# First image loaded with seven strips in flight instead of two, four of them ahead of the constants

**Trace summary.** The page is one execution under the profiler, slowest core; times in us unless marked ns, Lnnn a source line. Parts: engine busy times, 40 slices in busy tenths (PEclk is TensorE's granted clock), DMA queues, the critical chain, the costliest instruction groups (busy, mean ns, idle before and its releaser), DMA issues.

```text
span 2736.4 us, 106560 instructions
## 1 busy us (share of the span) xinstructions
PE 2521.7 (92%) x43050; PEld 2019.7 (74%) x43050; DVE 2186.2 (80%) x4859; ACT 2134.5 (78%) x3977; POOL 1380.4 (50%) x1378
## 2 busy tenths in 40 slices
PE   2888888888888998899799999999999999999999
PEld 1666666666666666698688888888888888888887
DVE  4888888888888888667778887888878888788885
ACT  2777677767776777566688988889888898888987
POOL 1555455545554555466345545545455454544544
PEclk9999999999999999899899999999999999999999
DMA  4222122212221111244201110111101111000000
GB/s 140 70 73 74 57 89 67 74 57 89 74 67 51 48 54 54 81 137 123 80 31 41 37 41 31 41 41 37 41 31 41 40 38 41 31 28 18 19 21 21
DMA packets 55794, 152.17 MB, mean 56 GB/s; under 512 B 6608, under 2 KB 20944, under 8 KB 55632
## 3 DMA queue, kind: packets, MB, share of 16 engines
q1 hardware_dynamic: 55632, 149.93, 17.2%
HBM read 98.52 MB, written 51.38 MB: 55 GB/s over the span
## 4 chain that ended last, share of the span: by engine, by line
PE 72%; DVE 18%; issue 4%; ACT 2%; POOL 2%; DMA 1%; DVEq 0%; SPq 0%; POOLq 0%; ACTq 0%
PE bank L1282 14%; PE bank L1283 14%; PE bank L1284 14%; PE bank L1535 12%; DVE mx L967 7%; PE bank L1437 6%; PE bank L1336 4%; DVE vx L960 3%; PE bank L1299 2%; ACT prob L672 2%; DVE gst L1012 1%; PE bank L1347 1%; DVE xc L953 1%; PE bank L1450 1%; POOL lnrs L514 1%
## 5 line engine op out<-in xcount | busy, mean ns | idle before, releaser
L608 POOL TENSOR_TENSOR hl<-hf,hh 128x448 fp32r<-128x448 f32 x448 | 516.8, 1154 | 661.3 <-ACT hh L818 661.3
L1172 DVE SCALAR_TENSOR_TENSOR bank<-oring,dw,bank 128x448 f32<-128x448 f32 x896 | 614.5, 686 | 20.1
L1535 PE MATMUL bank<-hw,w 128*128 128x448 f32 x896 | 390.7, 537 | 0.0
L815 ACT ACTIVATE hf<-bank,fc1b 128x448 f32<-128x448 f32 x448 | 282.1, 630 | 135.1 <-PE bank L1284 135.1
L1282 PE MATMUL bank<-t1h,w_hi 128*128 128x448 f32 x896 | 369.4, 412 | 5.4 <-DVE t1l L1189 5.4
L1283 PE MATMUL bank<-t1h,w_lo 128*128 128x448 f32 x896 | 330.3, 369 | 0.0
L1284 PE MATMUL bank<-t1l,w_hi 128*128 128x448 f32 x896 | 330.0, 368 | 0.0
L818 ACT ACTIVATE hh<-hf 128x448 fp32r<-128x448 f32 x448 | 259.6, 579 | 14.2
L809 ACT ACTIVATE hw<-bank,fc1b 128x448 f32<-128x448 f32 x448 | 265.8, 617 | 0.4 <-PE bank L1284 0.4
L967 DVE TENSOR_REDUCE mx<-bank 128x8 bf16<-128x512 f32 x448 | 248.2, 616 | 10.2 <-PE bank L1316 7.4
L520 POOL TENSOR_TENSOR xn_lo<-xn,xn_hi 128x512 fp32r<-128x512 f32 x112 | 128.7, 1149 | 251.1 <-ACT xn_hi L649 251.1
(11 more groups left out here) (164 smaller groups left out, 6586.0 us busy)
## 6 DMA issues: line engine op xcount, KB each, us to landing
ximg<-x SPq DMA_DIRECT2D x112, 448.0 KB, 3.4
ximg<-x_in SPq DMA_DIRECT2D x56, 448.0 KB, 3.5
x<-ximg SPq DMA_DIRECT2D x56, 448.0 KB, 2.5
y_out<-yb SPq DMA_DIRECT2D x112, 224.0 KB, 2.0
xs<-x_in SPq DMA_DIRECT2D x42, 448.0 KB, 3.4
wm<-wm_in SPq DMA_DIRECT2D x1, 512.0 KB, 4.1
w1f<-w_in SPq DMA_DIRECT2D x1, 512.0 KB, 5.1
w<-w_in SPq DMA_DIRECT2D x1, 512.0 KB, 6.5
```

Source lines behind the costliest of these rows:

```text
L608: g.tensor_tensor(hl[:, k, :], hf[:, k % 2, :], hh[:, k, :].bitcast(F32), ALU.subtract).then_inc(hl_ready, 1)
L815: a.activation(hf[:, k % 2, :], bank[j % FC1_BANKS][:, 0:BLOCK], ACT.Gelu, bias=fc1b[:, j:j + 1]).then_inc(hf_ready, 1)
L1172: m = d.scalar_tensor_tensor(acc, src, dw[:, k:k + 1], acc, ALU.mult, ALU.add)
L1535: m = mm(out, w2[:, j, :], hw[:, WHOLE_J.index(j), :], start=first, stop=last)
```

**Starting point.**

| | before |
|---|---|
| time, median of 3 runs | 2737.96 us (2734.21 to 2738.51) |
| profiled execution: time, span | 2738.23 us, 2736.4 us |
| PE busy (TensorE matmul) | 2521.7 us, 92% |
| DVE busy (VectorE) | 2186.2 us, 80% |
| ACT busy (ScalarE) | 2134.5 us, 78% |
| POOL busy (GpSimd) | 1380.4 us, 50% |
| mean granted TensorE clock | 0.986 of full speed |
| first load of a strip issued | 4.96 us |
| group statistics aggregated from | 37.94 us |

**Reference program.**

```python
x = x + L0_conv_ref(_gn(x), ...)   # attention in 8 x 8 windows, 8 heads
x = x + L1_conv_ref(_gn(x), ...)   # linear attention, 3x3 depthwise conv, projection, MLP

def _gn(v, G=32, eps=1e-05):
    g = v.reshape(B_, G, C_ // G, H_, W_)
    m = jnp.mean(g, axis=(2, 3, 4), keepdims=True)
    s = jnp.var(g, axis=(2, 3, 4), keepdims=True)
    return ((g - m) / jnp.sqrt(s + eps)).reshape(v.shape)
```

**Modification.** The two semaphores of the strips become seven, so that strip s is issued when strip s-7 has landed. SyncE issues the first four strips ahead of the constants, the other ten behind them. VectorE takes the statistics of the first four strips before it waits for the constants, and those of the other ten where all were taken before. The transfers, the statistics and their sizes are the same.

```diff
@@ -56,6 +56,8 @@
 FC1_BANKS = 4
 FC2_LAG = 4
 CTX_LAG = 2
+X0_FLIGHT = 7
+X0_AHEAD = 4
 QUAD = P // QUADS
 STRIP_PARTS = ((0, 4 * P), (4 * P, STRIP - 4 * P))
 NP = len(STRIP_PARTS)
@@ -193,7 +195,7 @@
 
         consts_loaded = sem("consts_loaded")
         late_loaded = sem("late_loaded")
-        x0_loaded = [sem(f"x0_loaded{n}") for n in range(2)]
+        x0_loaded = [sem(f"x0_loaded{n}") for n in range(X0_FLIGHT)]
         xb_loaded = sem("xb_loaded")
         xl_loaded = [sem(f"xl_loaded{n}") for n in range(2)]
         xs_loaded = sem("xs_loaded")
@@ -387,15 +389,19 @@
 
         @block.sync
         def _(sp):
+            def load_x0(s):
+                if s >= X0_FLIGHT:
+                    sp.wait_ge(x0_loaded[s % X0_FLIGHT], 16)
+                sp.dma_start(ximg[:, s * STRIP:(s + 1) * STRIP],
+                             x_d[0, :, s * STRIP:(s + 1) * STRIP]).then_inc(x0_loaded[s % X0_FLIGHT], 16)
+            for s in range(X0_AHEAD):
+                load_x0(s)
             for dst, src in ((vec, vec_d), (fc1b, fc1b_d), (dw, dw_d), (wm, wm_d), (cm, cm_d)):
                 sp.dma_start(dst[:], src).then_inc(consts_loaded, 16)
             for j in range(QUADS):
                 sp.dma_start(sel_f[32 * j:32 * j + 32, :], sel_d[:, 0:4 * P]).then_inc(consts_loaded, 16)
-            for s in range(STRIPS):
-                if s >= 2:
-                    sp.wait_ge(x0_loaded[s % 2], 16 * (s // 2))
-                sp.dma_start(ximg[:, s * STRIP:(s + 1) * STRIP],
-                             x_d[0, :, s * STRIP:(s + 1) * STRIP]).then_inc(x0_loaded[s % 2], 16)
+            for s in range(X0_AHEAD, STRIPS):
+                load_x0(s)
             sp.dma_start(w1f[:], w1_d).then_inc(late_loaded, 16)
             sp.dma_start(w2[:], w2_d).then_inc(late_loaded, 16)
 
@@ -857,6 +863,20 @@
         @block.vector
         def _(dve):
             d = nc.vector
+
+            def bn_halves(dst, src):
+
+
+                for h in range(2):
+                    m = d.bn_stats(dst(h), src[:, h * BLOCK:(h + 1) * BLOCK])
+                return m
+
+            def x0_stats(s):
+                dve.wait_ge(x0_loaded[s % X0_FLIGHT], 16 * (s // X0_FLIGHT + 1))
+                return bn_halves(lambda h: gst1[:, s * 2 + h, :], ximg[:, s * STRIP:(s + 1) * STRIP])
+
+            for s in range(X0_AHEAD):
+                x0_stats(s)
             dve.wait_ge(consts_loaded, 16 * NCONST)
             d.tensor_copy(ident16[:], cmat("ident"))
             dve.wait_ge(ones_set, 3)
@@ -1004,13 +1024,6 @@
                                 cm[:, k:k + 2, :].rearrange("p b c -> p (b c)"), ALU.add)
                 d.tensor_tensor(qb[:, i:i + 1], bank[b][:, 2 * P:2 * P + 1], v("blq"), ALU.add)\
                     .then_inc(bias_ready, 1)
-
-            def bn_halves(dst, src):
-
-
-                for h in range(2):
-                    m = d.bn_stats(dst(h), src[:, h * BLOCK:(h + 1) * BLOCK])
-                return m
 
             def next_stats(i, n):
 
@@ -1077,9 +1090,8 @@
                 normalise(NG - 1, 1, 1)
                 normalise(NG - 1, 1, 0)
 
-            for s in range(STRIPS):
-                dve.wait_ge(x0_loaded[s % 2], 16 * (s // 2 + 1))
-                m = bn_halves(lambda h: gst1[:, s * 2 + h, :], ximg[:, s * STRIP:(s + 1) * STRIP])
+            for s in range(X0_AHEAD, STRIPS):
+                m = x0_stats(s)
             m.then_inc(gst_ready, 1)
             dve.wait_ge(par_ready, 1)
             hold(dve)
```

**Estimate beforehand.** The prediction took the kernel's head to wait for image loads until 36.73 us. Statistics ending near 26 instead of 37.9 us save 11.9 us, less 1 us for slower landing, giving 2727 us, range 2722 to 2732.5.

**After the run.** About level: a run takes 0.37% less time than it did.

| | before | after |
|---|---|---|
| time, median of 7 runs | 2737.96 us (2734.02 to 2739.36) | 2727.3 us (2724.06 to 2732.23) |
| ratio of the times | | 0.9963, 95% interval 0.9952 to 0.9975 |
| profiled execution: time, span | 2738.23 us, 2736.4 us | 2729.53 us, 2727.7 us |
| mean granted TensorE clock | 0.986 | 0.984 |
| group statistics aggregated from | 37.94 us | 26.75 us |

The kernel is faster by 10.7 us, 0.37% (0.25 to 0.48%). The aggregation of the group statistics, behind which the serial chain to the first group of windows begins, starts 11.19 us earlier.

What follows compares the result with a forecast made beforehand.

Steps and rivals of the forecast that it cites:

- The end of the statistics moves from 37.9 to about 26 us: Head of the kernel: with more strips in flight, VectorE's statistics end 11.9 us earlier.
- 1 us for slower landing: Deduction from the 11.9 us gain, because seven transfers share the path and each lands more slowly.
- the constants in by 10.8 us: Loads at the start: four strips and the constants, 2.9 MB at 340 GB/s from about 2.2 us.
- 1.12 us a strip for VectorE: VectorE's statistics behind the constants: ten strips at this pace, ending near 26.0 us.
- The work on the constants: VectorE's work after the first four strips and before the other ten, put at 4.0 us.
- the path at 340 GB/s: Estimated rate of the early loads; the last 4.6 MB of strips would end near 24.3 us.
- They are no longer the limit.: Strip loads in the head end near 24.3 us, before VectorE's statistics end near 26.0 us.
- Four strips ahead of the constants: Start of the head: VectorE has done four strips by the time the constants are in, 10.8 us.
- Nearly all of that should reach the end.: Behind the statistics the chain is serial, so nearly all of the 11.9 us should shorten the whole time.
- The way it could have ended on the other side: Strip loads stay at 2.1 us each, constants only partly overlap; about 2735 us, no change; chance of same 0.11.

**Why the prediction was right.**

**The main cause** is the number of strips in flight. The kernel before, with the constants first and only the depth raised from two to seven, started the aggregation of the statistics at 26.90 us instead of 37.94 and took 11.5 us less; the whole change, 26.75 us and 10.7 us less. The strips in flight, times their 448 KB (458,752 bytes), over the median landing time give the rate at which the path works (the path is the way of the loads into the image buffer; each row is a kernel that loads the constants first):

| strips in flight | median landing | bytes in flight / landing | aggregation starts |
|---|---|---|---|
| 1 | 3.5 us | 131 GB/s | 55.38 us |
| 2 (before) | 4.2 us | 218 GB/s | 37.94 us |
| 3 | 4.5 us | 306 GB/s | 30.70 us |
| 7, constants first | 7.9 us | 406 GB/s | 26.90 us |

The last is what the transfers' view of that kernel shows slice by slice (first 40 us, GB/s in slices of 1 us):

```profile
GB/s 0 8 12 78 315 410 301 236 344 348 416 409 405 419 427 416 401 409 405 412 405 409 409 404 413 412 374 79 0 0 0 0 0 0 0 0 0 0 0 0
```

At 406 GB/s a strip would take 1.13 us of the path, yet alone it takes 3.5 us to land, so by this estimate about 2.4 us of a landing is more than its bytes need. The trace with one in flight shows where, for one strip from its issue to its landing (26.88 to 30.30 us, GB/s in 40 slices of 0.09 us):

```profile
GB/s 0 0 0 0 0 0 0 0 0 0 0 210 126 126 210 126 84 84 210 42 335 293 335 419 377 419 377 503 294 294 168 168 126 0 42 0 0 0 0 0
```

The path moves nothing for the first 0.9 us and the last 0.4 us, and only 42 to 210 GB/s in the 0.8 us behind that start. Further strips in flight fill these gaps. The Trainium skill, page "DMA: Bandwidth & Descriptors", section "Anatomy of one DMA", gives a fixed cost of about 2.0 us plus bytes over 436 GB/s, fitted for transfers issued by GpSimd; worked out for a strip, that is an estimate of 3.05 us. The 3.5 us measured here, for transfers issued by SyncE, lies 0.45 us above it.

**"The end of the statistics moves from 37.9 to about 26 us", less 1 us for slower landing.** Right in the sum: it moved by 11.19 us to 26.7 us, against 10.9 us forecast. Single terms were off and balanced each other, so that a forecast of 2727 us met 2727.3 is in part luck. I had the constants in by 10.8 us; they came at 12.13. The path had moved 2.97 MB by 10.8 us, which is what the four strips and the constants hold, but strips issued behind the constants, from 7.03 us, were already under way then. I took 1.12 us a strip for VectorE; without waits it needed 1.06, so ten strips took 10.62 us instead of 11.2. The work on the constants took 3.96 us, as estimated at 4.0. These three give 26.7 us instead of 26.0. The 1 us for slower landing had no row behind it. The strips did land later, 7.7 us after issue instead of 4.2, but behind the constants VectorE waited for none of them; that the three terms together came out 0.7 us late, near that 1 us, is chance. I had the path at 340 GB/s; behind the constants it reached over 400.

**"They are no longer the limit."** The loads of strips were forecast to drop out of the chain of waits. Right: behind the constants VectorE ran 20 statistics back to back, with no wait for a load.

**Four strips ahead of the constants were counted as part of the gain, with no separate price.** Beside the kernel with seven in flight and the constants first, they bring only 0.15 us at the aggregation. VectorE begins 3.69 us earlier (4.38 against 8.07 us), but the constants land later (12.13 against 8.07 us), and it idles 3.04 us waiting for them; another 0.21 us goes to a wait for the fourth strip. About half of the 4.06 us by which the constants are late is their issue: the last of them is issued at 6.54 instead of 4.49 us, behind four strips, and then takes 5.57 us to land instead of 3.56. VectorE's own busy time for the first four strips, 4.50 us instead of the 4.24 us that four strips take in one piece, uses up the rest. The order is worth something while the loads are the limit: the whole change held to two strips in flight moved the aggregation by 3.21 us and the time by 0.12% (0.03 to 0.21%).

**"Nearly all of that should reach the end."** The head is the stretch up to the aggregation. Borne out by the medians, as far as they can tell: 11.19 us at the head, 10.7 us at the end, with a 95% interval of 6.8 to 13.1 us. With one strip in flight the head came 17.44 us later and the end 18.75 us (12.9 to 21.4 us). A single pair of executions shows it less well. In the profiled pair the lead of 11.19 us is 8.70 us at the end. The loads into the image buffer on SyncE's timeline show where it shrinks; before the change:

```profile
98.25 0.36 SPq L420 DMA_DIRECT2D ximg<-x_in  x1
...
907.50 0.36 SPq L420 DMA_DIRECT2D ximg<-x  x1
```

and the same loads after it:

```profile
87.66 0.36 SPq L426 DMA_DIRECT2D ximg<-x_in  x1
...
898.63 0.36 SPq L426 DMA_DIRECT2D ximg<-x  x1
```

The lead is 10.59 us at the first, 8.87 us at the second, which lies behind the third change of images. Executions of the changed kernel alone lie 8.2 us apart, so a loss of 2.5 us in one pair lies within what executions differ by; that it shrinks up to there is read from one pair only, and what varies there was not tried.

**The way it could have ended on the other side**, strips no faster with more in flight and a time near 2735 us, was wrong: they came 2.1 us apart with two in flight, and with seven the path took 1.13 us for each.

**What to carry to other kernels.**

When an engine waits for a stream of loads and the path is busy but moves far less than it does elsewhere in the same trace, look at the landing time beside the number in flight. Bytes in flight over landing time give the rate whether the path is full or not, so that quotient alone does not name the limit. The landing time does: with two in flight a strip took 4.2 us against 3.5 us alone, while the rate rose from 131 to 218 GB/s, so there was room for more; with seven it took 7.9 us at 406 GB/s, near the most that the path moved in any of these traces. More in flight helps until the path or the consumer is full. Longer landing times do not harm the stream itself, but a small load issued behind it lands later too: the last constant took 5.57 us behind strips and 3.56 us ahead of them. Price each part of a change by itself: here the reordering, which took most of the edit, brought 0.15 us once the depth was there.

**What was not expected of the hardware.**

In the first groups of windows the lead of the changed kernel shrank by 0.8 us. The granted TensorE clock looks like the cause and is not shown to be. The same first scores (L1336, after the change L1348) stand in these two stretches, the first before the change, the second after (us, then busy us and instructions of PE, PEld, DVE, ACT, POOL, then clock, DMA share, GB/s):

```profile
58.00:68.00 10.00, 5.93 (x221) 4.77 (x221) 7.76 (x24) 5.51 (x11) 3.75 (x6) 1.00 0.17 49
```

```profile
47.00:57.00 10.00, 6.86 (x221) 5.53 (x221) 7.39 (x24) 4.85 (x9) 3.57 (x6) 0.83 0.17 48
```

TensorE's 221 matmuls took 6.86 us instead of 5.93 where the clock was 0.83 in the mean: between 52 and 54 us it was 0.50, the lower of the two levels (1.2 GHz). Two later places on TensorE's timeline tell whether that cost the lead anything, before the change:

```profile
66.07 0.94 PE L1299 MATMUL bank<-wm,xn 128*128 128x128 f32 x6 [1.42 <-issue]
...
70.69 0.55 PE L1347 MATMUL bank<-vx,prob 128*32 128x34 f32 x38 [0.51 <-issue]
```

and after it:

```profile
54.85 0.94 PE L1311 MATMUL bank<-wm,xn 128*128 128x128 f32 x6 [0.35 <-issue]
...
60.27 0.55 PE L1359 MATMUL bank<-vx,prob 128*32 128x34 f32 x38 [1.30 <-issue]
```

Behind the slow scores the next group of matmuls still starts 11.22 us earlier than before; on TensorE the slower clock only used up idle time, of which 0.35 us is left instead of 1.42. The lead falls to 10.42 us at the second place, where TensorE stands still in the middle of one line's matmuls for 1.30 us instead of 0.51, at a clock of 1.00 in both kernels, and waits for nothing that the profile shows. What made it stand longer stays open. Why the clock fell stays open too. TensorE had idled 2.06 us and then run matmuls one behind the other from 50.28 us, but the kernel before had idled 2.01 us ahead of the same matmuls and kept 1.00. In the same stretch the kernel with one strip in flight had 0.83, that with three 0.66, that with seven and the constants first 0.83, and the whole change with two in flight 0.74, so the kernel before is the exception among six traces.

With seven strips in flight and the constants first, the loads ran at 401 to 427 GB/s in every slice from 10 to 26 us. The Trainium skill, page "DMA: Bandwidth & Descriptors", section "Specifications", lists about 358 GB/s as the limit of the memory for one core, a stack's 716 GB/s divided between two cores; the measurement here, with one core in use, is above it, and decides. What two cores at once would get, no run here shows.
